# Attention between two feed-forward halves: late key blocks weighed for two heads at once, head outputs scaled by ScalarE and added by GpSimd

## The chip, the cores and the metric

One Trainium2 chip, all 8 of its cores, each with its own copy of the program and its own share of the queries; no data passes between cores. The metric is the device time of one execution in microseconds (us), that of the slowest core. Lower is better. The runs of the kernel before have a median of 175.36 us.

## The reference, cut to what matters

```python
# x: 2 x 1024 x 128, 16 heads of 64
x = x + 0.5 * ffn(layernorm(x))          # token shift, sigmoid gate, squared relu
q, k, v = heads(layernorm(x))            # with biases; rotary positions on q and k
scores = q @ k.T                         # causal: keys after the query are -inf
attn = softmax(scores / 8)
x = x + (attn @ v) @ wo.T + bo
x = x + 0.5 * ffn(layernorm(x))
```

## The kernel before, in words

Four cores share a sequence. Each takes a quarter of every 128-token block, with one token of overlap: 8 blocks x 33 = 264 queries (`NQ`). Keys and values are computed on every core for the whole sequence. A first stage does the first feed-forward half, a second one the projections and rotary sums of heads 0 to 7, the third goes over the 16 heads, and the last does the second feed-forward half on 264 tokens.

The program is written by hand: one instruction list per engine, with semaphores between them, so the order in the code is the order of execution on each engine. In the third stage every engine has a loop over heads `h`; "loop h" below is one pass of it. Of the 8 key blocks, block b is seen only by queries from 33 b on, so it has 264 - 33 b columns. `PARTS` groups the blocks in three parts, of which each fills one PSUM bank; five banks (`SCORE_BANKS`) are used in turn for the scores, three per head.

- **TensorE** (L1047 to L1077). `second_scores(h)` (L958) completes the scores of head h with the rests of the split operands and the row maximum. `weigh_tokens(h - 1, part)` (L996) multiplies the exponentials of the head before with the normalized tokens, summing over key blocks in bank 5; these are float32 products, which show as two matmul records each. `first_scores(h + 1 or h + 2, part)` (L934, masks L945) begins later heads, and waits until the exponentials of five banks ago are done. `transpose_max(h + 1)` (L974) and `max_rows(h + 1)` (L980) turn column maxima into row maxima. `project_out(h - 2)` (L1013) multiplies the weighed tokens with the joint value and output weights, which gives a head's output and, in one more column, its denominator. In loops 1 to 3 and 5 to 7 (`UNIT_AT`) there are also the projections of later heads, `project` (L920).
- **ScalarE**: `exponentials(h)` in three parts (L561), `begin_max(h + 2)` (L552), which copies the first block's scores as the start of the maximum, `round_unit` for the projections, and `copy_weighted(h - 1)` (L568), which brings the weighed tokens to SBUF.
- **VectorE**: `add_output(h - 3)`, a reciprocal of the denominators (L743) and three scaled sums into `XQ` (L750); `maximum` over key blocks (L720) for part 2 of head h + 1 and parts 0 and 1 of head h + 2; `reduce_max` (L725) and `shift_rows` (L735).
- **GpSimd**: the rotary sums of the projections, and the output bias added to `XQ` once. **SyncE** issues the DMAs that stack keys and queries.

Of the kernel before, what the change touches and what calls it, by code (L numbers as in the profile page):

```python
# [21 lines left out]
P = 128  # L22
# [30 lines left out]
PARTS = [[(0, 0), (1, 264)], [(2, 0), (4, 198), (3, 330)], [(5, 0), (7, 100), (6, 134)]]  # L53
PART_COLS = [496, 496, 200]
PART_START = [0, 496, 992]
P_COLS = sum(PART_COLS)

STRIPS = [[((0, 0), (1, 265))], [((2, 0), (4, 198)), ((3, 330),)], [((5, 0), (7, 100)), ((6, 134),)]]
# [49 lines left out]
def macaron(nc, x_in, halo_in, w_in, b_in, wv_in, wo_in, bv_in, bo_in, rope_k_in, rope_q_in, wr_t, wk_t, wv_t, mu_in,  # L108
            mask_in, tiles_in, first_in, out):
    ctx = ExitStack()  # L110
    with ctx:
# [59 lines left out]
        Y = sb("Y", [P, 2, NQ])  # L171
        recip = sb("recip", [QT, 2, QTILES])
        XQ = sb("XQ", [QT, QTILES, E])
# [3 lines left out]
        X3 = sb("X3", [QT, QTILES, E])  # L177
# [69 lines left out]
        weighted_copied = sem("weighted_copied")  # L247
        outputs_ready = sem("outputs_ready")
        recips_ready = sem("recips_ready")
        xq_ready = sem("xq_ready")  # L250
# [22 lines left out]
        def out_bank(h):  # L273
            return PROJ_BANK if h < H - 1 else MAX_BANK
# [108 lines left out]
        def _(pool):  # L383
# [75 lines left out]
            for unit in FIRST_UNITS[3:]:  # L459
                rotate(*unit)  # L460
            for h in range(H):
                if h - 1 in UNIT_AT:
# [13 lines left out]
        def _(act):  # L476
# [77 lines left out]
            def exponentials(h):  # L554
                for part in range(3):
                    act.wait_ge(shifted, score_no(h, part) + 1)
                    if h >= 2:
# [3 lines left out]
                    act.activation(PT[:, h % 2, PART_START[part]:PART_START[part] + n], PS[:, bank_of(h, part), 0:n],  # L561
                                   ACT.Exp).then_inc(exps_ready, 1)

            def copy_weighted(h):
                act.wait_ge(weighted_ready, h + 1)
                if h >= 2:
                    act.wait_ge(outputs_ready, h - 1)
                act.activation(Y[:, h % 2, :], PS[:, Y_BANK, 0:NQ], ACT.Copy).then_inc(weighted_copied, 1)  # L568

# [14 lines left out]
            for h in range(H):  # L584
                exponentials(h)
                if h + 2 < H:
                    begin_max(h + 2)
                if h == 0:
                    round_unit(*FIRST_UNITS[-1])
                if h - 1 in UNIT_AT:  # L590
                    round_unit(*UNIT_AT[h - 1])
                if h:
                    copy_weighted(h - 1)
# [14 lines left out]
        def _(dve):  # L608
# [129 lines left out]

            def add_output(h):

                bank = PS[0:QT, out_bank(h), 0:QTILES * OUT_PITCH].rearrange("p (t n) -> p t n", n=OUT_PITCH)
                dve.wait_ge(outputs_ready, h + 1)
                dve.reciprocal(recip[:, h % 2, :], bank[:, :, E]).then_inc(recips_ready, 1)  # L743
                dve.wait_ge(recips_ready, h + 1)
                if h == 0:
                    dve.wait_ge(xq_ready, 1)
                else:
                    dve.wait_ge(outputs_added, QTILES * h)
# [20 lines left out]
            for h in range(H):  # L769
                if h >= 3:  # L770
                    add_output(h - 3)
# [8 lines left out]
                if h + 2 < H:  # L780
                    maximum(h + 2, 0)
                if h + 1 < H:
                    shift_rows(h + 1)
                if h + 2 < H:
                    maximum(h + 2, 1)
            for h in range(H - 3, H):
# [28 lines left out]
        def _(pe):  # L815
# [80 lines left out]
            def project(g, u, half, h=0):  # L896
# [19 lines left out]
                elif h >= 3:  # L916

                    pe.wait_ge(outputs_added, QTILES * (h - 2))
# [4 lines left out]
            def first_scores(h, part):  # L923
# [13 lines left out]
                for strips in STRIPS[part]:  # L937
                    (b, start), width = strips[0], PITCH + extra(strips[0][0])
                    place, moving = bank[:, start:start + width], mask_bf[:, 1 - extra(b):PITCH + 1]
                    if len(strips) == 2:  # L940

                        distance, begin = strips[1][1] - start, bank_of(h, part) * CHUNK + start
                        place = banks[:, begin:begin + 2 * distance].rearrange("p (c n) -> p c n", c=2)[:, :, 0:width]
                        moving = moving.unsqueeze(1).to_broadcast([P, 2, width])
                    done = pe.matmul(place, ident_bf[:, :], moving, start=False, stop=False, skip_group_check=True)  # L945
# [37 lines left out]
            def weigh_tokens(h, parts):  # L983

                for part in parts:
                    pe.wait_ge(exps_ready, score_no(h, part) + 1)
                    if part == 0:
                        pe.wait_ge(ones_set, 1)
                        pe.wait_ge(aux_set, 1)
                        if h:  # L990
                            pe.wait_ge(weighted_copied, h)
                        else:
                            pe.wait_ge(products_ready, 2 * FIRST_FILLS)
                    for b, start in PARTS[part]:
                        col = PART_START[part] + start + extra(b)
                        done = pe.matmul(PS[:, Y_BANK, b * PITCH:NQ], XN[:, b, :], PT[:, h % 2, col:col + cols_of(b)],  # L996
                                         start=(b == 0), stop=(b == PARTS[2][-1][0]))
                if parts[-1] == 2:
                    done.then_inc(weighted_ready, 1)

            def project_out(h, tiles=range(QTILES)):
                pe.wait_ge(weighted_copied, h + 1)
                if h == 0:
                    pe.wait_ge(vo_ready, QUADS)

                pe.wait_ge(products_ready, 2 * fills_until(h + 2))
                if h == H - 1:

                    pe.wait_ge(aux_ready, H)
                elif h:  # L1010
                    pe.wait_ge(outputs_added, QTILES * h)
                for t in tiles:
                    done = pe.matmul(PS[0:QT, out_bank(h), t * OUT_PITCH:(t + 1) * OUT_PITCH],  # L1013
                                     Y[:, h % 2, t * QT:(t + 1) * QT], VO[:, h, :], start=True, stop=True)
                if tiles[-1] == QTILES - 1:
                    done.then_inc(outputs_ready, 1)
# [30 lines left out]
            for h in range(H):  # L1047
                second_scores(h)
                if h in UNIT_AT:
                    project(*UNIT_AT[h], 0, h)  # L1050
                if h:
                    weigh_tokens(h - 1, (0,))
                if h + 1 < H:
                    first_scores(h + 1, 2)
                if h in UNIT_AT:
                    project(*UNIT_AT[h], 1, h)
                if h:
                    weigh_tokens(h - 1, (1,))
                if h + 2 < H:
                    first_scores(h + 2, 0)  # L1060
                if h + 1 < H:
                    transpose_max(h + 1)
                if h:
                    weigh_tokens(h - 1, (2,))
                begun = h >= 2 and h not in UNIT_AT
                if begun:
                    project_out(h - 2, range(1))
                if h + 1 < H:
                    max_rows(h + 1)
                if h + 2 < H:  # L1070
                    first_scores(h + 2, 1)
                if h >= 2:
                    project_out(h - 2, range(begun, QTILES))
# [120 lines left out]
```

## Time and profile before

| what | us |
|---|---|
| median of 3 runs (174.69 to 175.72) | 175.36 |
| the profiled execution's own time | 174.93 |
| its span on the slowest core (core 7) | 173.1 |
| spans of the eight cores | 169.7 to 173.1 |
| busy in the span: TensorE / VectorE / GpSimd / ScalarE | 155.0 / 113.9 / 66.2 / 61.6 |

The span reaches from the first to the last profiled instruction; the execution's own time has what lies around it as well, 1.8 us here. Busy is the sum of an engine's work. TensorE's busy time is an upper bound, since the ends of its pipelined matmuls are modelled; what a step costs it is better read from one start to the next. Times in rows of the trace count from the span's start.

### The profile page before, as it was taken

What the parts mean: (1) busy time and instruction counts of PE and PEld (TensorE: products, weight loads), DVE (VectorE), ACT (ScalarE), POOL (GpSimd) and SP (SyncE); (2) the same over time, 40 slices, a digit from 0 to 9 for tenths busy, and PEclk for the clock granted to TensorE, in tenths of its full rate; (3) what the DMA queues carried; (4) which work ended last, traced back from release to release, by engine and by line L of the source; (5) the groups of instructions that cost most, each with busy time, mean ns of one, the idle gap of its engine ahead of it and who ended that gap; (6) DMA issues with size and microseconds to landing.
All of it is one profiled execution on the core that took longest, in us unless ns stands there. A gap on an engine that the chain in (4) does not pass through costs nothing.

```text
span 173.1 us, 3074 instructions; the slowest of 8 cores (169.7 to 173.1 us)
## 1 busy us (share of the span) xinstructions
PE 155.0 (90%) x1021; PEld 127.6 (74%) x1021; DVE 113.9 (66%) x344; ACT 61.6 (36%) x139; POOL 66.2 (38%) x82
## 2 busy tenths in 40 slices
PE   7499977779687889999999999999999999998991
PEld 2164763445366769989999999999999999997560
DVE  1651578796928375579977889977667776634422
ACT  3051350315051754134266224256243432334020
POOL 6420354689991465305588305388000000000200
PEclk9999999999997555899999999999999999999999
DMA  3999930005999934999949699748769700000001
GB/s 96 203 227 227 436 115 0 0 0 127 225 229 240 224 103 114 236 229 226 202 128 227 149 214 209 171 119 190 171 140 212 166 4 0 0 4 0 0 0 31
DMA packets 12852, 24.21 MB, mean 140 GB/s; under 512 B 2731, under 2 KB 8982, under 8 KB 12453
## 3 DMA queue, kind: packets, MB, share of 16 engines
q1 hardware_dynamic: 12837, 24.02, 58.8%
q8 instruction: 8, 0.13, 0.4%
q14 instruction: 7, 0.06, 0.1%
HBM read 8.93 MB, written 2.43 MB: 66 GB/s over the span
## 4 chain that ended last, share of the span: by engine, by line
PE 68%; DVE 12%; DMA 7%; POOL 5%; SPq 3%; issue 3%; ACT 1%; DVEq 0%; POOLq 0%
PE PS L996 22%; PE PS L958 8%; PE PS L934 8%; PE PS L1013 7%; PE PS L920 5%; PE PS L974 4%; DMA KS<-parts_k 3%; DMA X<-in_x 2%; DVE early L720 2%; PE PS L830 2%; POOL rstd L399 2%; DVE X L658 2%; PE PS L945 2%; DVE bn L611 2%; PE PS L862 1%
## 5 line engine op out<-in xcount | busy, mean ns | idle before, releaser
L996 PE MATMUL PS<-early,XN 128*128 128x264 f32 (+7 forms) x256 | 46.4, 316 | 0.0
L720 DVE TENSOR_TENSOR early<-PS,early 128x231 f32<-128x231 f32 (+6 forms) x112 | 32.8, 293 | 12.3 <-PE PS L945 9.3
L996 PEld LDWEIGHTS PS<-early,XN 128*128 128x128 f32 x256 | 38.0, 193 | 2.0
L934 PE MATMUL PS<-QS,KS 128*128 128x264 f32 (+7 forms) x128 | 27.6, 321 | 1.5 <-DMA KS<-parts_k 0.8
L442 POOL TENSOR_TENSOR rt<-rt 128x512 f32<-128x512 f32 (+1 forms) x22 | 23.3, 1081 | 10.4 <-DVE rt L696 10.4
L561 ACT ACTIVATE early<-PS 128x496 f32<-128x496 f32 (+1 forms) x48 | 20.8, 502 | 14.8 <-PE PS L958 14.8
L696 DVE SCALAR_TENSOR_TENSOR rt<-PS,b_all,rope_k 128x512 f32<-128x512 f32 x32 | 22.2, 743 | 1.9 <-PE PS L920 1.6
L934 PEld LDWEIGHTS PS<-QS,KS 128*128 128x128 f32 x128 | 21.3, 208 | 2.2 <-ACT VO L574 1.0
L446 POOL TENSOR_TENSOR parts_k<-rt,parts_k 128x512 f32<-128x512 f32 x14 | 17.6, 1274 | 12.9 <-ACT parts_k L544 12.9
L958 PE MATMUL PS<-QB,KB 67*128 67x264 f32 (+7 forms) x128 | 18.7, 291 | 0.4 <-DVE QB L735 0.4
L552 ACT ACTIVATE early<-PS 128x264 f32<-128x264 f32 x16 | 6.3, 391 | 33.7 <-PE PS L945 33.7
L958 PEld LDWEIGHTS PS<-QB,KB 67*128 67x128 f32 x128 | 17.3, 208 | 0.6 <-issue 0.6
L920 PE MATMUL PS<-xs,ws 128*128 128x512 f32 x48 | 14.7, 421 | 1.9 <-DVE rt L696 1.9
L470 POOL TENSOR_TENSOR var_eps<-mv,eps 88x3 f32<-88x3 f32 x1 | 0.2, 189 | 42.0 <-DVE mv L796 42.0
L1013 PE MATMUL PS<-VO,Y 128*88 128x130 f32 x96 | 15.4, 284 | 0.8 <-ACT Y L568 0.5
L830 PE MATMUL PS<-filler 128*128 128x512 bf16 x48 | 14.3, 447 | 1.1 <-POOL filler L384 1.1
L750 DVE SCALAR_TENSOR_TENSOR XQ<-PS,recip,XQ 88x128 f32<-88x128 f32 x48 | 13.8, 341 | 1.0 <-POOL XQ L466 0.5
L725 DVE TENSOR_REDUCE neg_max<-PS 88x3 f32<-88x384 f32 x16 | 8.8, 553 | 8.1 <-PE PS L974 8.1
L1013 PEld LDWEIGHTS PS<-VO,Y 128*88 128x88 f32 x96 | 11.0, 158 | 1.3 <-issue 0.6
L920 PEld LDWEIGHTS PS<-xs,ws 128*128 128x128 f32 x48 | 7.8, 189 | 4.9 <-DVE rt L696 4.2
L945 PE MATMUL PS<-mask_bf,ident_bf 128*128 128x66 bf16 (+3 forms) x80 | 11.0, 205 | 0.0
L446 POOL TENSOR_TENSOR parts_q<-rt,parts_q 128x264 f32<-128x264 f32 x8 | 5.8, 744 | 12.5 <-ACT parts_q L544 12.5
(105 smaller groups left out, 195.9 us busy)
## 6 DMA issues: line engine op xcount, KB each, us to landing
KS<-parts_k SPq DMA_DIRECT2D x64, 128.0 KB, 3.3
KB<-parts_k SPq DMA_DIRECT2D x32, 128.0 KB, 3.0
q_scratch<-parts_q SPq DMA_DIRECT2D x16, 132.0 KB, 2.3
QS<-q_scratch SPq DMA_DIRECT2D x8, 264.0 KB, 4.3
rope_k<-in_rope_k SPq DMA_DIRECT2D x1, 2048.0 KB, 15.7
QB<-q_scratch SPq DMA_DIRECT2D x4, 264.0 KB, 5.1
rt<-in_w SPq DMA_DIRECT2D x1, 1024.0 KB, 7.5
rope_q<-in_rope_q SPq DMA_DIRECT2D x1, 528.0 KB, 11.5
```

The lines of the kernel that those rows point to most:

```text
L442: pool.tensor_tensor(place[:, 2 * half, :], place[:, 2 * half, :], place[:, 3 - 2 * half, :], ALU.add).then_inc(sums_ready, 1)
L446: pool.tensor_tensor(unit_parts(g, u, 2 + half), place[:, 2 * half, :], unit_parts(g, u, half), ALU.subtract).then_inc(part_rests_ready, 1)
L561: act.activation(PT[:, h % 2, PART_START[part]:PART_START[part] + n], PS[:, bank_of(h, part), 0:n], ACT.Exp).then_inc(exps_ready, 1)
L696: dve.scalar_tensor_tensor(out=rt[:, n % 2, 2 * half + k, cols], in0=PS[:, fill_bank(fill), cols], scalar=b_all[:, g, what:what + 1], in1= ...
L720: dve.tensor_tensor(place, PS[:, bank_of(h, part), start:start + cols_of(b)], place, ALU.max).then_inc(max_steps, 1)
L830: pe.matmul(PS[:, bank, :], filler[:, 0:P], filler[:, :], start=True, stop=True)
L920: done = pe.matmul(place, weights[:, a, :], tokens[:, b, :], start=(n == 0), stop=(n == 2))
L934: pe.matmul(bank[:, start:start + cols_of(b) + extra(b)], KS[:, slot, b * P:(b + 1) * P], QS[:, h % Q_RING, b * PITCH - extra(b):], start= ...
L945: done = pe.matmul(place, ident_bf[:, :], moving, start=False, stop=False, skip_group_check=True)
L958: done = pe.matmul(bank[:, start:start + cols_of(b) + extra(b)], KB[:, slot, b * P:(b + 1) * P], QB[:, h % Q_RING, b * PITCH - extra(b):], ...
L996: done = pe.matmul(PS[:, Y_BANK, b * PITCH:NQ], XN[:, b, :], PT[:, h % 2, col:col + cols_of(b)], start=(b == 0), stop=(b == PARTS[2][-1][0]))
L1013: done = pe.matmul(PS[0:QT, out_bank(h), t * OUT_PITCH:(t + 1) * OUT_PITCH], Y[:, h % 2, t * QT:(t + 1) * QT], VO[:, h, :], start=True, st ...
```

## The change

- **Parts.** Part 2 holds blocks 5, 6, 7 in this order, with a gap, in 236 columns (200 before); its exponentials go to a buffer of their own, `PT_small`, for four heads. A mask that covers several blocks of a part is one matmul over all of them, four matmuls per head where there were five.
- **Pairs.** For heads 0 to 13, `weigh_tokens` sums blocks 0 to 4 only. In even loops `weigh_pair(h - 1)` multiplies blocks 5 to 7 of heads h - 2 and h - 1 in one matmul per block, into the rest of bank 5, and VectorE's `add_pair` adds the result to both heads' weighed tokens in `Y` (which now holds four heads). `project_out` goes one head later, h - 3.
- **Outputs.** For heads 0 to 11, VectorE only takes the reciprocal; ScalarE's `scale_output(h - 4)` scales the three tiles by it, at the head of its loop and ahead of `exponentials(h)`, and GpSimd adds them to `XQ`. For heads 12 to 15 VectorE does as before.
- **Order.** On TensorE the loops without a projection are written anew (below). ScalarE copies the weighed tokens ahead of `begin_max`; VectorE shifts the rows ahead of the maximum of part 0.

```diff
-PARTS = [[(0, 0), (1, 264)], [(2, 0), (4, 198), (3, 330)], [(5, 0), (7, 100), (6, 134)]]
+PARTS = [[(0, 0), (1, 264)], [(2, 0), (4, 198), (3, 330)], [(5, 0), (6, 102), (7, 202)]]
...
+STRIPS = [[(2, 0, 265)], [(2, 0, 198), (1, 331, PITCH)], [(3, 1, 101)]]
...
+            def scale_output(h):
+                act.wait_ge(recips_ready, h + 1)
...
+                if h >= 2:
+                    act.wait_ge(outputs_added, QTILES * (h - 1))
+                for t in range(QTILES):
+                    done = act.activation(scaled[:, h % 2, t, :], PS[0:QT, out_bank(h), t * OUT_PITCH:t * OUT_PITCH + E],
+                                          ACT.Copy, scale=recip[:, h % 2, t:t + 1])
+                done.then_inc(outputs_scaled, 1)
...
             for h in range(H):
+                if h >= 4:
+                    scale_output(h - 4)
                 exponentials(h)
+                if h:
+                    copy_weighted(h - 1)
                 if h + 2 < H:
                     begin_max(h + 2)
...
+            def add_pair(h):
+                dve.wait_ge(pair_ready, h // 2 + 1)
+                dve.wait_ge(weighted_copied, h + 1)
+                place = Y[:, (h - 1) % Y_RING:(h - 1) % Y_RING + 2, SMALL_START:NQ]
+                dve.tensor_tensor(place, pair_sums(), place, ALU.add).then_inc(pair_added, 1)
...
+            def add_output(h):
+                pool.wait_ge(outputs_scaled, h + 1)
...
+                pool.tensor_tensor(XQ[:, :, :], XQ[:, :, :], scaled[:, h % 2, :, :],
+                                   ALU.add).then_inc(outputs_added, QTILES)
...
+            def weigh_pair(h):
+                pe.wait_ge(exps_ready, score_no(h, 2) + 1)
+                pe.wait_ge(weighted_copied, h + 1)
+                slot = (h - 1) % SMALL_RING
+                for b, start in PARTS[2]:
+                    col = start + extra(b)
+                    done = pe.matmul(pair_sums()[:, :, b * PITCH - SMALL_START:], XN[:, b, :],
+                                     PT_small[:, slot:slot + 2, col:col + cols_of(b)],
+                                     start=False, stop=(b == PARTS[2][-1][0]), skip_group_check=True)
+                done.then_inc(pair_ready, 1)
...
                 if h:
+                    weigh_tokens(h - 1, 0, slice(0, 1))
+                first_scores(h + 1, 2)
                 if h:
+                    weigh_tokens(h - 1, 0, slice(1, 2))
+                if h >= 3:
+                    project_out(h - 3)
+                transpose_max(h + 1)
+                if h:
+                    weigh_tokens(h - 1, 1)
+                max_rows(h + 1)
                 if h + 2 < H:
                     first_scores(h + 2, 0)
                     first_scores(h + 2, 1)
+                if h and h % 2 == 0:
+                    weigh_pair(h - 1)
```

The order of the instructions at three places, before and in the change. First ScalarE, one loop without a projection (before with the start of the next); L561/L595 are the exponentials, L552/L580 the start of the maximum, L568/L614 the copy of the weighed tokens, L606 the new scaling.

```order
L561 ACTIVATE early<-PS 128x496 [waits weighted_ready,shifted] x2
L561 ACTIVATE early<-PS 128x200 [waits weighted_ready,shifted]
L552 ACTIVATE early<-PS 128x264 [waits max_transposed,scores_ready]
L568 ACTIVATE Y<-PS 128x264 [waits outputs_ready,weighted_ready]
L561 ACTIVATE early<-PS 128x496 [waits weighted_ready,shifted] x2
```

```order
L606 ACTIVATE X<-PS,recip 88x128 [waits outputs_added,recips_ready]
L606 ACTIVATE X<-PS,recip 88x128 x2
L595 ACTIVATE early<-PS 128x496 [waits weighted_ready,shifted] x2
L595 ACTIVATE PT_small<-PS 128x236 [waits pair_ready,weighted_ready,shifted]
L614 ACTIVATE Y<-PS 128x264 [waits outputs_ready,weighted_ready]
L580 ACTIVATE early<-PS 128x264 [waits max_transposed,scores_ready]
```

Three scalings, the first of which waits for a reciprocal, now stand ahead of the exponentials, and the copy has moved ahead of the start of the maximum.

VectorE, from the end of an even loop into the next one, in the change; L768 are the maxima (128x231 is part 0, the three from 128x198 part 1, the three from 128x99 part 2), L773 the reduction, L783 the row shift, L792 the sum of a pair, L800 the reciprocal.

```order
L773 TENSOR_REDUCE neg_max<-PS 88x3 [waits max_transposed]
L783 TENSOR_TENSOR QB<-PS,tile_of 3x264 [waits shifted,max_rows_ready]
L768 TENSOR_TENSOR early<-PS,early 128x231 [waits max_begun,scores_ready]
L792 TENSOR_TENSOR Y<-PS,Y 128x2x99 [waits weighted_copied,pair_ready]
L768 TENSOR_TENSOR early<-PS,early 128x198 [waits max_steps,scores_ready]
L768 TENSOR_TENSOR early<-PS,early 128x132 [waits max_steps]
L768 TENSOR_TENSOR early<-PS,early 128x165 [waits max_steps]
L800 RECIPROCAL recip<-PS 88x3 [waits outputs_scaled,outputs_ready]
L768 TENSOR_TENSOR early<-PS,early 128x99 [waits max_steps,scores_ready]
```

The reciprocal keeps its place behind the maxima of part 1, with the pair's sum ahead of these in even loops; the three scaled sums that followed it are gone.

TensorE, twelve rows of a loop without a projection, before and in the change: L996/L1058 weigh (128x264 and 128x231 are part 0, the three from 128x198 part 1, the three from 128x99 part 2), L934/L994 with L945/L1000 are first scores and masks (128x264 starts part 0, 128x100 part 2), L974/L1031 the transposes, L980/L1037 the row transpose, L1013/L1093 the output projection. Before, from the weighing of part 1:

```order
L996 MATMUL PS<-early,XN 128x198
L996 MATMUL PS<-early,XN 128x132
L996 MATMUL PS<-early,XN 128x165
L934 MATMUL PS<-QS,KS 128x264
L934 MATMUL PS<-QS,KS 128x232
L945 MATMUL PS<-mask_bf,ident_bf 128x2x33
L974 MATMUL PS<-ident,early 88x128 x3
L996 MATMUL PS<-early,XN 128x99
L996 MATMUL PS<-early,XN 128x33
L996 MATMUL PS<-early,XN 128x66
L1013 MATMUL PS<-VO,Y 88x130
L980 MATMUL PS<-ident,neg_max 3x88
```

In the change, right behind the second scores:

```order
L1058 MATMUL PS<-early,XN 128x264
L994 MATMUL PS<-QS,KS 128x100
L994 MATMUL PS<-QS,KS 128x66
L994 MATMUL PS<-QS,KS 128x34
L1000 MATMUL PS<-mask_bf,ident_bf 128x3x33
L1058 MATMUL PS<-early,XN 128x231
L1093 MATMUL PS<-VO,Y 88x130 x3
L1031 MATMUL PS<-ident,early 88x128 x3
L1058 MATMUL PS<-early,XN 128x198
L1058 MATMUL PS<-early,XN 128x132
L1058 MATMUL PS<-early,XN 128x165
L1037 MATMUL PS<-ident,neg_max 3x88
```

The first scores of part 2 have moved into the weighing of part 0, the output projection ahead of the transposes, and the first scores of parts 0 and 1 behind the row transpose, next to each other. In loops with a projection the order stays, without the weighing of part 2 between transposes and row transpose.

## Rows read from the trace of the kernel before

**Rows 1.** Busy time, share of the span and instructions of each engine.
```profile
PE 155.0 (90%) x1021; PEld 127.6 (74%) x1021; DVE 113.9 (66%) x344; ACT 61.6 (36%) x139; POOL 66.2 (38%) x82
```

**Rows 2.** Timeline of TensorE, loop 10: start, duration, line, operation, count.
```profile
124.99 1.07 PE L958 MATMUL PS<-QB,KB 67*128 67x264 f32 x8
125.89 1.08 PE L996 MATMUL PS<-early,XN 128*128 128x264 f32 x4
126.65 0.58 PE L934 MATMUL PS<-QS,KS 128*128 128x100 f32 x3
127.07 0.23 PE L945 MATMUL PS<-mask_bf,ident_bf 128*128 128x68 bf16 x2
127.14 1.09 PE L996 MATMUL PS<-early,XN 128*128 128x198 f32 x6
127.96 0.51 PE L934 MATMUL PS<-QS,KS 128*128 128x264 f32 x2
...
128.34 0.51 PE L974 MATMUL PS<-ident,early 128*88 128x128 f32 x3
128.69 0.78 PE L996 MATMUL PS<-early,XN 128*128 128x99 f32 x6
129.31 0.41 PE L1013 MATMUL PS<-VO,Y 128*88 128x130 f32 x2
...
129.58 0.55 PE L934 MATMUL PS<-QS,KS 128*128 128x198 f32 x3
...
130.04 0.66 PE L1013 MATMUL PS<-VO,Y 128*88 128x130 f32 x4
130.45 1.07 PE L958 MATMUL PS<-QB,KB 67*128 67x264 f32 x8
```

**Rows 3.** Timeline of ScalarE, loop 10; in brackets the idle time before and its releaser.
```profile
125.50 1.29 ACT L561 ACTIVATE early<-PS 128x496 f32<-128x496 f32 x3 [1.06 <-PE PS L958]
128.55 0.39 ACT L552 ACTIVATE early<-PS 128x264 f32<-128x264 f32 x1 [1.76 <-PE PS L945]
```

**Rows 4.** Timeline of VectorE, loop 10 into loop 11.
```profile
128.89 0.55 DVE L725 TENSOR_REDUCE neg_max<-PS 88x3 f32<-88x384 f32 x1 [0.81 <-PE PS L974]
129.36 0.38 DVE L720 TENSOR_TENSOR early<-PS,early 128x231 f32<-128x231 f32 x1
129.83 0.42 DVE L735 TENSOR_TENSOR QB<-PS,tile_of 3x264 fp32r<-3x264 f32 x1
130.28 1.06 DVE L720 TENSOR_TENSOR early<-PS,early 128x198 f32<-128x198 f32 x3
131.26 0.17 DVE L743 RECIPROCAL recip<-PS 88x3 f32<-88x3 f32 x1
```

**Rows 5.** Groups by line and form: busy us, mean ns of one; idle before.
```profile
L561 ACT ACTIVATE early<-PS 128x496 f32<-128x496 f32 x32 | 17.1, 581 | 14.8 <-PE PS L958 14.8
L561 ACT ACTIVATE early<-PS 128x200 f32<-128x200 f32 x16 | 5.5, 343 | 0.0
L525 ACT ACTIVATE xq<-PS 128x128 fp32r<-128x128 f32 x2 | 0.6, 278 | 4.7 <-PE PS L824 4.7
L720 DVE TENSOR_TENSOR early<-PS,early 128x198 f32<-128x198 f32 x16 | 5.8, 364 | 0.9 <-PE PS L945 0.3
L466 POOL TENSOR_TENSOR XQ<-XQ,bo 88x384 f32<-88x384 f32 x1 | 1.0, 995 | 0.0
```

**Rows 6.** Three stretches: length, busy of five engines, TensorE's clock, DMA share, GB/s.
```profile
28.00:32.00 4.00, 2.51 (x15) 1.36 (x14) 3.50 (x17) 1.08 (x4) 2.20 (x3) 1.00 0.00 0
49.00:54.00 5.00, 3.61 (x32) 3.18 (x30) 1.65 (x6) 2.35 (x5) 3.62 (x4) 0.99 1.05 236
54.00:71.00 17.00, 15.00 (x68) 13.24 (x69) 9.46 (x25) 7.71 (x15) 7.46 (x6) 0.50 0.72 169
```

**Rows 7.** Timeline of TensorE, the second scores of loop 1 and what follows.
```profile
65.59 1.89 PE L958 MATMUL PS<-QB,KB 67*128 67x264 f32 x8
67.30 1.01 PE L920 MATMUL PS<-xq,ws 128*128 128x264 f32 x3
```

More of the change, by code:

```diff
@@ L783, in _ @@
                     shift_rows(h + 1)
+                if h + 2 < H and h not in UNIT_AT:
+                    maximum(h + 2, 0)
+                if h and h % 2 == 0:
+                    add_pair(h - 1)
                 if h + 2 < H:
                     maximum(h + 2, 1)
-            for h in range(H - 3, H):
+            for h in range(H - 4, H):
                 add_output(h)
@@ L936, in first_scores @@
                               skip_group_check=True)
[L937 to L945, printed above, removed]
+                for count, start, distance in STRIPS[part]:
+                    begin = bank_of(h, part) * CHUNK + start
+                    strips = banks[:, begin:begin + count * distance].rearrange("p (c n) -> p c n", c=count)
+                    done = pe.matmul(strips[:, :, 0:PITCH], ident_bf[:, :],
+                                     mask_bf[:, 1:1 + PITCH].unsqueeze(1).to_broadcast([P, count, PITCH]),
+                                     start=False, stop=False, skip_group_check=True)
                 done.then_inc(scores_ready, 1)
@@ L981, in max_rows, with weigh_tokens @@
                              ).then_inc(max_rows_ready, 1)
[L983 to L998, printed above, removed]
+            def weigh_tokens(h, part, blocks=slice(None)):
+                pe.wait_ge(exps_ready, score_no(h, part) + 1)
+                if part == 0 and not blocks.start:
+                    pe.wait_ge(ones_set, 1)
+                    pe.wait_ge(aux_set, 1)
+                    if h:
+                        pe.wait_ge(weighted_copied, h)
+                        if h % 2 == 0:
+                            pe.wait_ge(pair_added, h // 2)
+                    else:
+                        pe.wait_ge(products_ready, 2 * FIRST_FILLS)
+                last = 2 if h >= PAIRED_HEADS else 1
+                for b, start in PARTS[part][blocks]:
+                    col = PART_START[part] + start + extra(b)
+                    moving = (PT_small[:, h % SMALL_RING, col:col + cols_of(b)] if part == 2 else
+                              PT[:, h % 2, col:col + cols_of(b)])
+                    done = pe.matmul(PS[:, Y_BANK, b * PITCH:NQ], XN[:, b, :], moving,
+                                     start=(b == 0), stop=(b == PARTS[last][-1][0]), skip_group_check=True)
+                if part == last:
@@ L1046, in _ @@
             first_scores(1, 1)
-            for h in range(H):
+            for h in range(H - 1):
                 second_scores(h)
```

140 lines of the change are left out of this document (86 added, 54 removed).

## The prediction, made before the changed kernel was timed

> **What bounds the kernel now.** I began with the busy table of the page: TensorE is busy for 155.0 of the 173.1 us [rows 1], no other engine comes near. Then I read TensorE's own order of work for one loop without a projection, loop 10, which runs from the second scores at 124.99 to the next ones at 130.45: 5.46 us with work starting back to back [rows 2]. In this list the end of a row is modelled, so a step is read from the start of one row to the start of the next: second scores 0.90, weighing of part 0 0.76, first scores of part 2 with two masks 0.49, weighing of part 1 0.82, first scores of part 0 with a mask 0.38, the three transposes 0.35, weighing of part 2 0.62, first scores of part 1 with masks 0.46, and the output projection with the row transpose 0.27 + 0.41 = 0.68. Together 5.46: before, TensorE waits for nobody here.
>
> Then the other two engines in the same loop. ScalarE starts the first exponential 0.51 after the second scores start (125.50), and has sat idle for 1.06 before it [rows 3]. VectorE's last maximum (part 1) starts at 130.28, 0.24 after the masks that it needs have given way to the next work at 130.04 [rows 2], and takes 0.98 up to the reciprocal at 131.26, which is 0.81 after the second scores of the next loop began [rows 4]. So the reciprocal comes late in the cycle; today nobody waits for it, since only VectorE's own scaling follows.
>
> **What the change takes away.** Seven pairs of heads weigh blocks 5 to 7 in six matmuls rather than twelve. The six take 0.62 for one head although their columns are few (99, 66, 33), and the six of part 1 (198, 132, 165 columns) take 0.82 [rows 2]. The paired six have 198, 132 and 66, so between the two; I take 0.75. Saved: 7 x (2 x 0.62 - 0.75) = 3.4. One mask matmul less per head: two take 0.07 [rows 2], so 16 x 0.035 = 0.6. TensorE's work falls by 4.0. VectorE loses three scaled sums for 12 heads and gets seven pair sums; it isn't full in these loops [rows 4], so this is worth nothing on the path. The sum on GpSimd, about 1.0 each [rows 5], has a whole loop's time, and in loops 5 to 8 it delays a rotation by about as much; its keys are needed two loops later.
>
> **What the change puts in the path.** ScalarE now scales head h-4 ahead of the exponentials of head h. The reciprocal that this needs still stands on VectorE behind the last maximum of head h+1. And TensorE's first scores of part 2 of head h+1 reuse the bank of part 0 of head h, so they wait for its first exponential. Queued behind that wait are the weighing, the output projection, the transposes and the scores of the head after, on which VectorE's next maxima wait, then the next reciprocal: a closed ring. The new order also puts the first scores of part 0 and part 1 of head h+2 side by side at the loop's end, so both maxima fall late. Going around once, from the end of the first exponential of head h, with 0.05 for a signal between engines other than TensorE (an estimate: on VectorE alone the next row starts 0.03 after the end of the last, 130.25 to 130.28, [rows 4]):
>
> - TensorE, by [rows 2]: signal 0.05, first scores of part 2 0.45, second half of weighing part 0 0.35 (231 of its 495 columns), projection and row transpose 0.68, transposes 0.35, part 1 0.82, first scores of part 0 0.38: 3.08.
> - ScalarE starts the copy for the maximum 0.21 after the scores end (128.55 against 128.34, [rows 2, 3]) and needs 0.39 [rows 3]: 3.68.
> - VectorE by [rows 4]: 0.05, maximum of part 0 0.38, part 1 0.98, reciprocal 0.17: 5.26.
> - ScalarE: signal 0.05, the scaling, the first exponential 0.58 [rows 5].
>
> No row shows a scaling of 128 columns by a column of numbers. A plain copy of 128 columns takes 0.278 [rows 5]. Lower end for three: exponentials of 496 columns take 0.58 each, but three (496, 496, and 200, which takes 0.34) cover only 1.29 [rows 3, 5], so some 0.1 overlaps and three scalings hold the next exponential back by 0.52. Upper end: three copies of 264 columns at 0.39 [rows 3] without overlap, 1.17. I take three plain copies without overlap, 0.83, nearest in size. The Trainium skill (ScalarE: Activation LUTs, What ACT_TABLE_LOAD costs) says that each per-partition pointer operand adds about 93 ns to an activation; no run here shows it, and an estimate by it is 3 x (0.386 - 0.093) = 0.88, and the sum would be 0.4 us higher. The lower end, 0.52, would make the sum 2.5 us less, and the upper end 2.7 more, over eight loops.
>
> The ring is then 5.26 + 0.05 + 0.83 + 0.58 = 6.72 for an odd head. For an even head the pair stands in it: first scores of part 1 0.46 (3.54), paired weighing 0.75, 0.20 until VectorE starts (as 128.89 after 128.69, [rows 2, 4]), pair sum 0.36 (a sum of 198 columns, [rows 5]), maximum 0.98, reciprocal 0.17, signal, scaling, exponential: 7.46. The mean is 7.09, of which TensorE works 5.2 and stands idle 1.9 in one piece.
>
> The sum by loops: 9 to 14, three odd and three even, 3 x (1.26 + 2.00) = 9.8. Loops 4 and 8 follow loops with a projection, where the output projection (0.65) stands after the last scores, so the reciprocal ends 0.74 after the second scores start, the exponential at 2.20, and TensorE, there at 1.31 (0.90 + 0.41), waits 0.94; with 4.80 of its own work and 0.75 for the pair: 6.49, +1.0 each. Loop 5 follows an even one: exponential at 3.17, TensorE there at about 2.16 (0.90, some 0.50 for three products of 264 columns, estimated from the 0.35 of two scores, and 0.76), +1.0. Loop 6 gets a pair, +0.75; its lost part-2 weighing gives nothing, since it had covered the wait from the transposes to the row transpose (0.20 + 0.55 + 0.05, [rows 4]). Loops 1 to 3 and 7: +0.1. Loop 0 loses the first scores that lay in the same wait, at half clock: +0.6. The tail, with one more projection in it: +0.2. Together +14.5. The profiled execution took 174.93, 0.43 under the median: 189.4.
>
> **TensorE's clock.** In the stretch 49 to 54 TensorE was busy 3.61 of 5.00, and from 54 to 71 the granted clock was 0.50 (1.2 GHz), although TensorE was busy 15 of 17 us in it [rows 6]. There the second scores took 1.71 (65.59 to 67.30) [rows 7] instead of 0.90 [rows 2]. The new loops make TensorE busy 5.2 of 7.1, with one long wait in each. Against it: 28 to 32 with 2.51 of 4.00 stayed at full clock. The slowest of eight cores counts, and the loops repeat seven times. The Trainium skill (TensorE: Matmul & The Clock Gate, Part 1: The HAM clock gate) puts it that "the default state is throttled, and activity releases the throttle"; the rows agree in direction, and no run yet shows this loop. One stretch of 17.0 us at half clock: TensorE's 5.2 becomes 10.4 and bounds the loop, so 1.6 loops go by instead of 2.4, a loss of 0.76 x 7.09 = 5.4. That gives 189.4 + 5.4 = 194.8, the forecast: **195**.
>
> **The rivals.**
> - The waits come, the clock stays: **189.4** (187 to 192 by the ends of the scaling; I count 185 to 190.5). For it: 28 to 32. Against it: 49 to 54.
> - The clock is low throughout loops 8 to 14: 7 x 3.3 more, **212**.
> - Half the waits: ScalarE's scalings overlap, and signals are quicker than I put them; some 8 us of the 14.5 remain, **183**. Against it: the order on VectorE is fixed, and the two rows that matter most (0.98 and 0.58) are measured.
> - Faster, **170.9** (174.93 - 4.0): the first exponential of head h is no longer the last thing that TensorE waits for. It decides at a point that can be told: TensorE reaches those scores 1.31 after the second scores start; with 0.05, 0.58, 0.83 and 0.05 before it, the reciprocal must be over 0.20 before they start. Today it starts 0.81 after [rows 4], and the new order moves it later. For it: that the wait, which is read from the program, stood idle before and has no row.
> - The paired weighing saves nothing, as its columns come from two places of the buffer: 3.4 more on TensorE, but it would hide partly in its new waits; it moves each case by at most 2.
>
> **How the numbers follow.** Waits and some loss of clock (190.5 to 205) 0.42; waits alone 0.28; half of them (177 to 185) 0.12; clock low throughout 0.07; faster 0.07, of which 0.06 by over 0.5%; the rest, 0.04, is small sums of both signs, from no change to a little slower. A change under 0.5%, about 0.9 us, can't be told from none here. Range 180 to 205, which leaves out the low clock throughout, the faster case and part of the half case. Faster 0.06, the same 0.03, slower 0.91.
>
> **What would show it.** In the profile after: TensorE idle some 1.5 to 2 us per loop ahead of the first scores of part 2, released by ScalarE's exponential; ScalarE's scaling released by VectorE's reciprocal; that reciprocal 1.5 or more after the second scores start; loops of some 6.7 and 7.5 us in turn; the paired weighing near 0.75; a second stretch at 0.50 of the clock after 110 us. It is wrong if TensorE's loops stay under 5.5 us, if the scaling starts before the second scores, or if the wait stands at another row.

## The result, and the profile after

The changed kernel takes **200.36 us** (median of 4 runs, 199.84 to 209.2) against 175.03 for the kernel before in the same session: a ratio of 1.143, 95% interval 1.137 to 1.149. The forecast was 195.0. The 209.2 is one execution in which the cores of one die ran at a lower clock; ratios here and below leave out such executions, and those more than 1.5% above the fastest of their kernel.

The page of the profiled execution (200.63 us), slowest core: busy time (PE is TensorE, PEld its weight loads, DVE VectorE, ACT ScalarE, POOL GpSimd), then TensorE's granted clock in 40 slices.

```profile
PE 164.8 (83%) x963; PEld 133.2 (67%) x963; DVE 106.4 (54%) x315; ACT 70.5 (35%) x175; POOL 78.1 (39%) x94
...
PEclk9999999999555589999999999666978599669998
```

TensorE has fewer instructions than before (963 against 1021, [rows 1]) and yet 9.8 us more busy time. The clock row tells why: it has a second low region, in pieces from slice 26 on, and a matmul at the lower level is longer. So I look first at a core that keeps the higher level through most of it. Cores 1 and 6 are the two ends (span, mean granted clock):

```profile
core 1: 198.8 us, clock 0.876
...
core 6: 189.4 us, clock 0.928
```

Core 6, TensorE's timeline from the second scores of loop 13 to those of loop 14, at full clock (in brackets the idle time before a row and its releaser):

```profile
154.18 1.05 PE L1015 MATMUL PS<-QB,KB 67*128 67x264 f32 x8
155.09 0.69 PE L1058 MATMUL PS<-early,XN 128*128 128x264 f32 x2
157.26 0.51 PE L994 MATMUL PS<-QS,KS 128*128 128x100 f32 x3 [1.48 <-ACT early L595]
...
160.38 0.54 PE L994 MATMUL PS<-QS,KS 128*128 128x198 f32 x3
...
160.84 1.05 PE L1015 MATMUL PS<-QB,KB 67*128 67x264 f32 x8
```

The loop takes 6.66, not 5.46 [rows 2]. TensorE stands before the first scores of part 2 (L994), and what releases them is ScalarE's exponential (L595). ScalarE and VectorE of the same core, over the start of loop 14:

```profile
162.76 0.87 ACT L606 ACTIVATE X<-PS,recip 88x128 f32<-88x128 f32 x3 [1.78 <-DVE recip L800]
163.52 1.05 ACT L595 ACTIVATE early<-PS 128x496 f32<-128x496 f32 x2
```

```profile
161.08 1.56 DVE L768 TENSOR_TENSOR early<-PS,early 128x231 f32<-128x231 f32 x4 [0.41 <-PE PS L1000]
162.56 0.17 DVE L800 RECIPROCAL recip<-PS 88x3 f32<-88x3 f32 x1
```

Read them backwards: the exponential (163.52) stands behind the scaling (162.76), that waits for the reciprocal (162.56), that stands behind the maxima (161.08), and these waited for scores that TensorE began only at 160.03 and 160.38, because it had stood still before. The reciprocal starts 1.72 after the second scores (162.56 - 160.84); before it was 0.81, and nobody waited [rows 2, 4]. It is the closed ring of the prediction. Behind an even loop, here at the start of loop 13, one more link shows, the pair's sum, and the reciprocal starts 1.48 after the second scores (155.66 - 154.18):

```profile
154.41 0.36 DVE L792 TENSOR_TENSOR Y<-PS,Y 128x198 f32<-128x198 f32 x1 [0.38 <-PE PS L1070]
154.69 1.05 DVE L768 TENSOR_TENSOR early<-PS,early 128x198 f32<-128x198 f32 x3
155.66 0.17 DVE L800 RECIPROCAL recip<-PS 88x3 f32<-88x3 f32 x1
```

Core 1's view of waits (total, times, longest) shows the same two waits over the whole program:

```profile
ACT X L606 <- DVE recip L800: 22.8, 12, 2.9
...
PE PS L994 <- ACT early L595: 11.3, 9, 1.7
```

Core 1 in stretches from one start of the second scores to the next, loops 8 to 14 (length, busy of five engines, granted clock, DMA share, GB/s):

```profile
116.35:122.90 6.55, 5.96 (x49) 5.41 (x48) 2.76 (x9) 3.50 (x10) 4.95 (x6) 1.00 0.59 126
122.90:132.70 9.80, 8.32 (x43) 7.44 (x42) 3.07 (x11) 3.24 (x9) 3.45 (x3) 0.65 0.72 159
132.70:141.69 8.99, 7.59 (x49) 6.86 (x49) 3.46 (x11) 2.85 (x8) 0.99 (x1) 0.81 0.77 177
141.69:150.12 8.43, 6.80 (x44) 6.05 (x42) 3.09 (x10) 2.72 (x8) 0.99 (x1) 0.80 0.01 3
150.12:160.88 10.76, 9.04 (x50) 8.18 (x49) 3.53 (x11) 2.99 (x9) 0.99 (x1) 0.68 0.00 0
160.88:167.53 6.65, 5.17 (x44) 4.63 (x42) 3.00 (x10) 2.72 (x8) 0.99 (x1) 1.00 0.00 0
167.53:177.70 10.17, 8.03 (x42) 6.93 (x41) 3.13 (x10) 2.59 (x8) 0.99 (x1) 0.66 0.01 2
```

A mean of 0.65 over 9.80 us is 6.9 us at 0.50 (1.2 GHz) and the rest at 1.00: (1 - 0.65) x 2 x 9.80. Over the five disturbed loops that makes 27 us. Core 6 has one such piece, in loop 10, which takes 10.72 there; its other loops are at 1.00.

Lengths of the loops at full clock, in us, by the starts of the second scores (after: core 6, and loop 10 from loop 12, which is alike; loop 1 varies from core to core in both kernels and is left out):

| loop | before | predicted | after |
|---|---|---|---|
| 0 | 5.91 | 6.51 | 6.59 |
| 2 / 3 / 7 | 7.00 / 7.03 / 7.03 | +0.1 in all, with loop 1 | 7.13 / 6.99 / 7.01 |
| 4, 8 | 5.46 | 6.49 | 6.55 |
| 5 | 6.36 | 7.4 | 7.31 |
| 6 | 7.02 | 7.8 | 7.78 |
| 9, 11, 13 | 5.46 | 6.72 | 6.65, 6.82, 6.66 |
| 10, 12 | 5.46 | 7.46 | 7.68 |
| 14 | 5.22 | 7.46 | 7.53 |

### The profile page after: what moved, and what is told of

The parts are those of the page before. It is cut to its first block, busy times and chain, and to the rows that moved or that the text cites. A ratio compares the mean times of both kernels' runs of the same rounds, so it can differ in the third digit from the quotient of the medians.

```text
span 198.8 us, 3005 instructions; the slowest of 8 cores (189.4 to 198.8 us)
## 1 busy us (share of the span) xinstructions
PE 164.8 (83%) x963; PEld 133.2 (67%) x963; DVE 106.4 (54%) x315; ACT 70.5 (35%) x175; POOL 78.1 (39%) x94
## 4 chain that ended last, share of the span: by engine, by line
PE 50%; DVE 22%; issue 8%; DMA 6%; ACT 6%; POOL 4%; SPq 3%; ACTq 0%; DVEq 0%; POOLq 0%
PE PS L1058 12%; PE PS L994 8%; DVE early L768 7%; PE PS L1093 6%; DVE rt L744 6%; PE PS L1031 3%; PE PS L1015 3%; PE PS L1070 3%; PE PS L980 3%; DMA KS<-parts_k 3%; ACT early L595 2%; DMA X<-in_x 2%; ACT X L606 2%; DVE neg_max L773 2%; PE PS L890 2%
## 5 line engine op out<-in xcount | busy, mean ns | idle before, releaser
L768 DVE TENSOR_TENSOR early<-PS,early 128x231 f32<-128x231 f32 (+6 forms) x112 | 32.8, 293 | 31.4 <-PE PS L1000 26.3
L1058 PE MATMUL PS<-early,XN 128*128 128x264 f32 (+4 forms) x160 | 41.8, 392 | 0.0
L994 PE MATMUL PS<-QS,KS 128*128 128x264 f32 (+7 forms) x128 | 28.1, 337 | 13.4 <-ACT early L595 11.3
L994 PEld LDWEIGHTS PS<-QS,KS 128*128 128x128 f32 x128 | 22.8, 231 | 18.3 <-ACT early L595 15.0
L484 POOL TENSOR_TENSOR XQ<-XQ,X 88x384 f32<-88x384 f32 x12 | 11.9, 995 | 57.1 <-ACT X L606 53.3
L1058 PEld LDWEIGHTS PS<-early,XN 128*128 128x128 f32 x160 | 30.5, 230 | 1.5
L614 ACT ACTIVATE Y<-PS 128x264 f32<-128x264 f32 x16 | 6.3, 391 | 46.8 <-PE PS L1058 46.8
L606 ACT ACTIVATE X<-PS,recip 88x128 f32<-88x128 f32 x36 | 10.5, 358 | 22.8 <-DVE recip L800 22.8
L595 ACT ACTIVATE early<-PS 128x496 f32<-128x496 f32 x32 | 16.9, 582 | 3.6 <-PE PS L1015 3.6
L1093 PE MATMUL PS<-VO,Y 128*88 128x130 f32 x96 | 16.5, 317 | 0.5 <-ACT Y L614 0.5
L773 DVE TENSOR_REDUCE neg_max<-PS 88x3 f32<-88x384 f32 x16 | 8.9, 554 | 14.2 <-PE PS L1031 14.2
L980 PE MATMUL PS<-xs,ws 128*128 128x512 f32 x48 | 14.7, 421 | 1.9 <-DVE rt L744 1.9
L1093 PEld LDWEIGHTS PS<-VO,Y 128*88 128x88 f32 x96 | 14.3, 186 | 1.5 <-ACT Y L614 0.6
L783 DVE TENSOR_TENSOR QB<-PS,tile_of 3x264 fp32r<-3x264 f32 x16 | 6.8, 424 | 10.1 <-PE PS L1037 9.9
L1031 PE MATMUL PS<-ident,early 128*88 128x128 f32 x48 | 10.5, 340 | 1.4 <-DVE early L768 1.4
L1000 PE MATMUL PS<-mask_bf,ident_bf 128*128 128x66 bf16 (+1 forms) x64 | 11.2, 217 | 0.0
```

The lines of the kernel that those rows point to most:

```text
L595: act.activation(place, PS[:, bank_of(h, part), 0:n], ACT.Exp).then_inc(exps_ready, 1)
L768: dve.tensor_tensor(place, PS[:, bank_of(h, part), start:start + cols_of(b)], place, ALU.max).then_inc(max_steps, 1)
L980: done = pe.matmul(place, weights[:, a, :], tokens[:, b, :], start=(n == 0), stop=(n == 2))
L994: pe.matmul(bank[:, start:start + cols_of(b) + extra(b)], KS[:, slot, b * P:(b + 1) * P], QS[:, h % Q_RING, b * PITCH - extra(b):], start= ...
L1031: done = pe.transpose(PS[0:QT, MAX_BANK, t * P:(t + 1) * P], col_max[:, h % 2, t * QT:(t + 1) * QT], ident[:, :])
L1058: done = pe.matmul(PS[:, Y_BANK, b * PITCH:NQ], XN[:, b, :], moving, start=(b == 0), stop=(b == PARTS[last][-1][0]), skip_group_check=True)
```

## The experiments

Nine kernels, in three groups; the ones of a group were timed on the same chip beside the kernel before. Where an edit is made to the changed kernel, "after" names it.

**1. ScalarE's scaling behind the exponentials** (e1_scale_behind). If the scaling ahead of the exponentials closes the ring, moving it opens it.

```diff
             for h in range(H):
-                if h >= 4:
-                    scale_output(h - 4)
                 exponentials(h)
+                if h >= 4:
+                    scale_output(h - 4)
```

> The changed kernel with ScalarE's scaling moved behind the three exponentials of its loop; nothing else moves. Theory of the ring (the scaling ahead of the exponentials waits for a reciprocal that comes late): the first exponential ends some 1.1 us after the second scores start, TensorE reaches the first scores of part 2 at 1.3 and doesn't wait there; it then waits some 0.5 ahead of the output projection, for the scaling. Loops 9 to 14 near 5.4 and 6.2 in turn instead of 6.65 and 7.67, no low clock after 110 us, about 181 us. Rival (the new order of TensorE and the paired weighing cost by themselves, whatever ScalarE does): loops stay above 6.4, over 190 us.

184.89 us, ratio 1.054 (1.048 to 1.061). Loops 9 to 14 take 5.47, 6.47, 5.61, 6.47, 5.48, 6.33, and no core shows a low clock from loop 3 on. The first scores wait no more; another wait took their place. Its waits on TensorE, loops 9 to 14:

```profile
PE PS L1093 <- ACT X L606: 2.9, 6, 0.6
PE PS L1070 <- ACT Y L614: 0.5, 1, 0.5
```

Now the output projection (L1093) waits for the bank that the scaling empties. So 15 us went, and the expected time was 4 us too good: the scaling has a deadline on the other side as well.

**2. The reciprocal ahead of the late maxima** (e2_recip_early). The same ring, cut at VectorE.

```diff
             for h in range(H):
-                if h >= 4:
+                if h - 1 in UNIT_AT and h >= 4:
                     add_output(h - 4)
...
+                if h >= 4 and h + 1 < H and h not in UNIT_AT:
+                    add_output(h - 3)
```

> The changed kernel with the reciprocal of head h-3 taken in loop h, right behind the row shift and ahead of the maxima, in the loops without a projection; the scaling stays ahead of the exponentials. Ring: the reciprocal that loop h+1 needs is there before its second scores start, the ring is cut at VectorE, and loops 9 to 14 fall to 4.8 to 5.0 (odd) and 5.6 to 5.8 (even), under the 5.46 of before in the mean; loops 4 and 8 stay at 6.5; about 178 us. Rival (the place of the scaling on ScalarE is at fault by its own 0.8 us, not by its wait): odd loops stay above 5.5. Rival (new order): above 6.4, over 190 us.

180.69 us, ratio 1.030 (1.022 to 1.039): 20 of the 25 us go with the place of one small reciprocal per loop. Loops 9 to 14 are 5.25, 5.84, 4.91, 5.84, 4.91, 5.69; loops 4 and 8, where the edit doesn't reach, stay at 6.55. These lengths are near the expected ones, but the time is 2.7 us above the 178: what is left over the kernel before lies in loops 0, 2, 4, 6 and 8. VectorE, loop 11: the reciprocal follows the row shift now, and ScalarE's scaling starts 0.03 after its end.

```profile
140.14 0.42 DVE L783 TENSOR_TENSOR QB<-PS,tile_of 3x264 fp32r<-3x264 f32 x1 [0.37 <-PE PS L1039]
140.59 0.18 DVE L800 RECIPROCAL recip<-PS 88x3 f32<-88x3 f32 x1
```

```profile
140.80 0.87 ACT L606 ACTIVATE X<-PS,recip 88x128 f32<-88x128 f32 x3
141.57 1.05 ACT L595 ACTIVATE early<-PS 128x496 f32<-128x496 f32 x2
```

**3. TensorE kept busy in the wait** (e3_filler). This leaves every wait as it is and takes away only TensorE's idleness: six matmuls into a bank that is free, ahead of the scores that wait.

```diff
+                if h >= 9:
+                    keep_busy(6, MAX_BANK)
                 first_scores(h + 1, 2)
```

> The changed kernel with six filler matmuls of 512 bf16 columns (some 1.3 us) put into TensorE's wait ahead of the first scores of part 2 in loops 9 to 14, which write to the free bank 6. They add work where TensorE stands idle and take no wait away. If the clock falls because TensorE stands idle there: no low clock in loops 9 to 14 on any core, loops at 6.65 and 7.67 on all of them, 188 to 191 us, and the difference from the changed kernel is what the clock cost. If the low clock has another cause: low stretches as before, 198 us or more.

191.83 us, ratio 1.096 (1.088 to 1.103). More work made the kernel 8.5 us shorter (200.36 - 191.83, from two sessions, in which the kernel before took 175.03 and 175.53). Core 1, loops 9 to 12 and 14, the same five that were disturbed above:

```profile
126.50:133.15 6.65, 6.47 (x49) 5.22 (x48) 3.00 (x10) 3.10 (x9) 3.47 (x3) 1.00 0.63 137
133.15:140.83 7.68, 7.26 (x56) 6.01 (x55) 3.53 (x11) 2.99 (x9) 1.00 (x1) 1.00 0.92 208
140.83:147.65 6.82, 6.49 (x50) 5.23 (x48) 3.09 (x10) 2.71 (x8) 0.99 (x1) 1.00 0.43 99
147.65:155.32 7.67, 7.25 (x55) 6.00 (x55) 3.53 (x11) 2.98 (x9) 0.99 (x1) 1.00 0.00 0
...
161.98:169.51 7.53, 6.61 (x47) 5.23 (x47) 3.13 (x10) 2.59 (x8) 0.99 (x1) 1.00 0.00 0
```

All eight cores show these lengths and no low clock from loop 3 on. The loops came as expected; the time is 0.8 above the 188 to 191. So the late falls of the clock make some 8.5 us of the loss, and 16.8 us (0.0956 of 175.53) remain. These 16.8 are not waits alone: on seven of e3's cores the early low stretch reaches into loop 2, which takes about 8.75 there instead of 7.13, and in the profiled execution of the changed kernel it does so on two cores only. So the 8.5 is a net figure; core 1 alone lost 11.8 us in its five disturbed loops, against their lengths at full clock.

The Trainium skill (TensorE: Matmul & The Clock Gate, Part 1: The HAM clock gate) says that TensorE's clock is throttled by default and that activity lifts the throttle. This pair of runs agrees: 0.65 to 0.81 in the five loops with the waits empty, and 1.00 with them filled.

**4. Pairs and new order alone, outputs left on VectorE** (e4_vector_outputs), and **5. the scaling alone, in the order before, without pairs** (e5_scale_alone). Of the first, the lines that fall out; of the second, those that are put into the kernel before:

```diff
-                if h >= 4:
-                    scale_output(h - 4)
                 exponentials(h)
...
-                if h < SCALED_HEADS:
-                    return
```

```diff
             for h in range(H):
+                if 3 <= h < SCALED_HEADS + 3:
+                    scale_output(h - 3)
                 exponentials(h)
```

> The changed kernel with the outputs scaled and added by VectorE for all heads, as before the change; pairs, parts and the new order of TensorE stay. Ring: ScalarE's exponentials wait for no reciprocal; VectorE's three scaled sums delay the maximum of part 2 by some 0.4, so loops 9 to 14 near 5.4 and 6.2, about 179 us. Rival (new order and pairs cost by themselves): loops above 6.4, over 190 us.

> The kernel before with the scaling alone: for heads 0 to 11 VectorE takes the reciprocal, ScalarE scales head h-3 ahead of the exponentials of head h, GpSimd adds. No pairs, old parts, old order of TensorE. Ring: the reciprocal still starts 0.81 after the second scores; with 0.17, 0.05, 0.77 for three scalings and 0.58 the first exponential ends near 2.4, TensorE is at the first scores of part 2 at 1.66, so loops 8 to 14 go from 5.46 to about 6.2, loops with a projection stay, 180 to 182 us. Rival (the scaling is harmless, the order does the harm): 174 to 176 us.

e4: 182.53 us, ratio 1.040 (1.034 to 1.047), loops 9 to 14 at 5.43, 6.46, 5.44, 6.46, 5.44, 6.32. The time is 3.5 above the expected, and the even loops 0.1 to 0.3. Its TensorE waits, loops 9 to 14, are at the projection (L1085 there), for VectorE's scaled sums:

```profile
PE PS L1085 <- DVE XQ L801: 2.7, 6, 0.6
```

e5: 180.84 us against 175.79, loops 9 to 13 at 6.14 each, near the expected 6.2; its ratio, 1.029 by the medians, has no interval. There the first scores wait for the exponential, as in after (L962, L575):

```profile
PE PS L962 <- ACT early L575: 2.5, 6, 0.4
```

Each half is a loss by itself, some 7 and 5 us, and together they cost more than the sum (16.8 without the late falls of the clock). The reciprocal says why: on core 6 it starts 1.72 and 1.48 after the second scores in e4, as in the changed kernel, and 0.81 after them in e5, as before. So pairs and new order delay the reciprocal, and with the scaling in the ring this delays TensorE. How e4's loss divides between pairs and order was not run apart.

**6. All three places mended** (e6_all_mended): reciprocals early in all loops, the projection between transposes and row transpose in loops with a projection, and in loop 0 the first scores ahead of the transposes again.

```diff
                     shift_rows(h + 1)
+                if 3 <= h < H - 1:
+                    add_output(h - 3)
...
                     transpose_max(h + 1)
+                    if h >= 3:
+                        project_out(h - 3)
                     max_rows(h + 1)
...
+                if h == 0:
+                    first_scores(2, 0)
                 transpose_max(h + 1)
```

> The changed kernel with the reciprocal early in all loops (behind the row shift), in loops with a projection the output projection between the transposes and the row transpose, and in loop 0 the first scores of part 0 ahead of the transposes again. Ring: no loop waits for an exponential; loops 9 to 14 near 4.8 and 5.7; the saved part-2 weighing shows at last, 173 to 175 us, a little faster than before. Rival (the pairs can't pay, as their sum stands in VectorE's way): 176 us or more.

Ratio 1.003 (0.9995 to 1.006): by this the loss is gone, but the expected gain isn't there. The median of all 13 executions is 177.89 (175.48 to 178.79), 1.2% above the 175.79 of the kernel before: seven of them took 177.89 or more. So not every execution is level, and the time of the rival, 176 us or more, came nearer than the theory's; its reason, that pairs can't pay, is answered by e7 below. Loops 9 to 14 are as in e2, loops 4 and 8 at 5.85. In loops 9 to 14 TensorE still waits for the exponential that stands behind the scaling (the queue of its weight loads):

```profile
PEld PS L994 <- ACT early L595: 1.4, 4, 0.5
```

**7 to 9. The scaling moved further** in the all-mended kernel: between the first and second exponential (e7_scale_between), ahead of the third (e8_scale_after_two), behind all three (e9_mended_behind). The first of them:

```diff
                     act.activation(place, PS[:, bank_of(h, part), 0:n], ACT.Exp).then_inc(exps_ready, 1)
+                    if part == 0 and h >= 4:
+                        scale_output(h - 4)
...
-                if h >= 4:
-                    scale_output(h - 4)
                 exponentials(h)
```

> Edit: the kernel with all three places mended (reciprocals early, projection ahead of the row transpose, loop 0's scores ahead of the transposes), and ScalarE's three scaled copies moved from ahead of the exponentials to between the loop's first and second exponential. Theory (what is left of the loss is that the first exponential stands behind the scaled copies, so that TensorE's first scores of part 2 wait some 0.3 us for a free bank in loops 4, 8, 9, 10, 12 and 14): these waits go, loops 9 to 14 near 5.25, 5.5, 4.9, 5.5, 4.9, 5.4, the kernel 1.5 to 2 us shorter than the all-mended one, 174 to 175, ratio to before about 0.99. Rival (the wait moves to the second exponential's bank): same loops as all mended, ratio 1.00.

> Edit: as the last one, but with the scaled copies behind the second exponential, ahead of the third. Theory (first and second exponential's banks are the ones waited for): as the last one or 0.2 us better in the even loops; the third exponential, 236 columns, comes 0.8 us later, and with it the pair sums of odd loops, for which TensorE waits nowhere in the profile: ratio about 0.99. Rival: the third exponential is waited for by the paired weighing, and even loops gain nothing: ratio 1.00.

> Edit: as the last two, but with the scaled copies behind all three exponentials, ahead of the copy of the weighed values, where ScalarE idles 2.2 to 2.4 us. Theory: the ring's waits go as in the two others, but the last scaling, in loop 15, now comes behind the last exponentials, and the tail grows by up to 1.0 us, as it did when this was tried without the other mends: ratio 0.99 to 1.00. Rival: the copies push the copy of the weighed values back, and the projections wait: over 1.00.

| scaling stands | ratio (95%) | loops 9 to 12 |
|---|---|---|
| ahead of the exponentials (e6) | 1.003 (0.9995 to 1.006) | 5.25, 5.84, 4.91, 5.84 |
| behind the first (e7) | 1.0015 (0.998 to 1.005) | 4.91, 5.70, 4.91, 5.70 |
| behind the second (e8) | 1.015 (1.011 to 1.019) | 5.22, 6.01, 5.22, 6.01 |
| behind the third (e9) | 1.038 (1.034 to 1.042) | 5.48, 6.26, 5.48, 6.26 |

All three missed the expected ratio of 0.99 (0.99 to 1.00 for e9). In e7 the waits went, but its even loops take 5.70 where 5.5 was expected. What costs e8 and e9 time is a deadline that the theory left out (e9's rival names the projections, for another reason): TensorE's projection needs the bank that the scaling empties. In e8 (core 2, loop 11) it starts 0.72 after the weighing ahead of it, in e7 (core 1, loop 11) 0.45 after. In e9 the wait shows as such (here in loop 11), as in e1:

```profile
133.53 0.87 PE L1093 MATMUL PS<-VO,Y 128*88 128x130 f32 x6 [0.36 <-ACT X L606]
```

Of the four places, the one behind the first exponential is the one where nobody waits. There TensorE runs from one loop to the next without a wait, and the price of a pair can be read (e7, core 1, end of loop 10 to the start of loop 12):

```profile
129.40 0.97 PE L1070 MATMUL PS<-PT_small,XN 128*128 128x198 f32 x6
130.19 1.06 PE L1015 MATMUL PS<-QB,KB 67*128 67x264 f32 x8
...
135.10 1.06 PE L1015 MATMUL PS<-QB,KB 67*128 67x264 f32 x8
136.01 0.69 PE L1058 MATMUL PS<-early,XN 128*128 128x264 f32 x2
```

The paired weighing takes 0.79 (129.40 to 130.19). Two loops take 4.91 + 5.70 = 10.61 where before they took 10.92 [rows 2]: a pair saves 0.31, the new order's cost included.

With the ring gone the change is worth nothing (by the median of all twelve executions of e7 it is 0.6% too long, 176.66 against 175.66), and the loops of e7 say where its saving stays (core 0, against core 0 before). Loops 9 to 14 gain 0.82 together, loop 5 gains 0.30. Loops 3 and 7 gain nothing: there, as the prediction argued for loop 6, the weighing of part 2 had stood in a wait, so taking it out frees no time; but loops 2, 4, 6 and 8 pay for the paired one, 0.11 + 0.22 + 0.40 + 0.23. The tail pays 0.30. That is +0.13 us in all, loop 1 left out (on core 7 of e7 the early low clock costs 1.6 more, in loop 2). Pairs for heads 8 to 13 alone would keep the gain of loops 9 to 14 and avoid the loops that pay. By these rows I estimate 0.5 to 0.8 us, hardly more than can be told from none; it wasn't tried.

## Why the prediction was right, and where a size was off

- **The ring.** The mechanism was right: same releaser, same order, loops of 6.65 to 6.82 and 7.53 to 7.68 for the 6.72 and 7.46 worked out. The reciprocal starts 1.72 and, behind an even loop, 1.48 after the second scores, for "1.5 or more". Cutting the ring at either engine (e1, e2) takes 15 and 20 us away, clock included. The prediction went round from one first exponential to the next. Counted so on ScalarE of core 6, the step with a pair takes 7.43 (149.19 to 156.62) for 7.46, and the one without takes 6.90 (156.62 to 163.52) for 6.72. VectorE's part accounts for 0.12 of the latter: its maxima of parts 0 and 1 take 1.48 up to the reciprocal (161.08 to 162.56), for the 0.38 + 0.98 counted.

```profile
149.19 1.05 ACT L595 ACTIVATE early<-PS 128x496 f32<-128x496 f32 x2
...
156.62 1.05 ACT L595 ACTIVATE early<-PS 128x496 f32<-128x496 f32 x2
```

- **The scaling.** Three take 0.76 to the next exponential (162.76 to 163.52), for 0.83. One lasts 358 ns (below), 80 more than the plain copy's 278 [rows 5]. The sum "without overlap" came out near by luck, since two errors cancel: each is longer than a plain copy, and they overlap by some 0.1. The Trainium skill (ScalarE: Activation LUTs, What ACT_TABLE_LOAD costs) has about 93 ns for a pointer operand. The 80 measured here nearly agree.

```profile
L606 ACT ACTIVATE X<-PS,recip 88x128 f32<-88x128 f32 x36 | 10.5, 358 | 22.8 <-DVE recip L800 22.8
```

- **The sum at full clock.** Predicted +14.5; the loops and the tail of e3 (core 4) give +15.3 without loop 1, of which 10.5 is loops 9 to 14 (predicted 9.8). The time of e3 is +16.8. The rest was not in the prediction: the early stretch at half clock reaches into loop 2 on seven of e3's eight cores. Counted over one execution of each kernel, loop 2 is so long on none of 16 cores in the two kernels with the order before (before, e5), on 24 of 40 in those with the changed loop 0 (after, e1 to e4) and on 8 of 32 where loop 0 has its scores back ahead of the transposes (e6 to e9). So the order of loop 0 seems to be part of it; what the other part is stays open.
- **The clock.** The step that was mis-sized. Predicted: one stretch of 17.0 us, 5.4 us. Measured: some 8.5 us by e3, and not one stretch but pieces, 27 us in all on core 1 (11.8 us lost there against the full-clock loops) and 6.9 on core 6 (3.0 lost in loop 10). The slowest of eight cores counts, and a term for one stretch has no room for that. Of the 5.4 from 195.0 to 200.4 this is 3.1, and the 16.8 in place of 14.5 the other 2.3.
- **The pairs.** Predicted: 4.0 us less work on TensorE, 3.4 for seven pairs and 0.6 for masks, so about 0.56 for a pair with the masks of its two heads. Measured: 0.31 in its place, which would be 2.2 for seven. The paired weighing takes 0.79 for 0.75, and an odd loop has 4.91 left where 5.46 - 0.62 - 0.04 = 4.80 was counted. In after the ring hid this size.
- **The rivals.** "The clock stays" is e3's kernel, not this one. "Low throughout" did not come either: even core 1 was at the lower level for 27 of the 61 us of loops 8 to 14. "Faster" was to decide at a reciprocal over 0.20 before the second scores. In e2 it starts 0.14 before them (140.59, next second scores 140.73): the ring is open, small waits remain, and e6 is level with the kernel before. But 170.9 isn't reached by any of them, because the 4.0 isn't there. "Half the waits" is ruled out by the loops' lengths.

## What to carry to other kernels

Before an operation goes to an engine that looks idle, write down what stands behind it in that engine's queue and when its input is ready: idle time of ScalarE before the input exists is of no use. Work moved ahead of a link that others wait for closes a ring, and its price is once per loop; look for the slot with a deadline on both sides, here between two exponentials. Work that is saved inside a wait saves nothing, and a wait in the bounding engine can cost twice, once as itself and once by the clock.

## What the runs showed of the hardware that was not expected

- TensorE's waits of only 1.5 to 1.7 us in loops of 6.7 to 7.7 us went with falls of the clock from 2.4 to 1.2 GHz, on the eight cores at different loops: core 1 in five of loops 9 to 14, core 6 in one. e1 and e4, with waits of up to 0.6 in loops of 5.4 to 6.5, lost none from loop 3 on.
- Filling those waits with matmuls whose result nobody reads took 8.5 of 200.4 us away, net of an early low stretch that was longer in that run.
